# A fused attention and feed-forward kernel: the loop over its middle steps is written out, with constant waits

## The chip, the core and the metric

The kernel runs on one core of one Trainium2 chip. The core has five engines with an instruction stream of their own: TensorE (PE; its weight loads are PEld), VectorE (DVE), ScalarE (ACT), GpSimd (POOL) and SyncE (SP), which issues the DMAs here. The engines meet only through semaphores. The metric is the time of one execution in microseconds of the device. The median of three runs of the kernel before is 1227.69 us (1225.2 to 1227.72).

## What is computed

The input x is 4 x 1024 x 512 in float32. Two layers follow, each with a layer norm before and behind it and a residual sum:

```python
x = x + _layernorm(attn(_layernorm(x), W_qkv, W_out))
x = x + _layernorm(ffn(_layernorm(x), w_gate_up, w_proj))
```

The attention is a linear one, 16 heads of 32, elementwise with running sums over the sequence:

```python
q, k = phi(q), phi(k)                 # phi(x) = elu(x) + 1
out = q * cumsum(k * v) / (q * cumsum(k) + 1e-9)
out = (out @ W_out.T) * HD ** -0.5
```

The feed-forward layer quantizes its weights to three values per group of 64, and computes `rms_norm(silu(gate) * up) @ w_proj.T` with a hidden width of 2048.

## The kernel before, in words

The 4096 rows of x are cut into 8 chunks of 512 rows (NC = 8). The chunks go through a software pipeline: step s does the attention of chunk s and the feed-forward layer of chunk s - 1, so that TensorE always has matmuls of one of the two. `start()` of each engine is steps 0 and 1, with the weights' preparation between them. Then `run_steps` calls the engine's `step(s, Step(...))` for steps 2 to 8. `Step` holds the options of a step: odd or even (an odd step continues the running sums of the step before), attention or not, whether a further chunk follows, and the two special last steps (`early` for step 7, `last` for step 8).

Until the change, steps 2 to 5 run as an instruction loop of two rounds: a round is an even step `2 * i` and an odd step `2 * i + 1`, with i = 1 and 2 in a register. Each engine has its own copy of this loop, with its own head and its own branch at the end, and no barrier between the engines. Semaphores count upward through the whole kernel, so in the loop the value of a wait depends on i and is computed in a register ahead of the wait. Steps 6, 7 and 8 stand behind the loop, written out, with constant waits. Step 6 has the same options as steps 2 and 4.

In one step the order is this. TensorE runs twelve attention groups (`group`, L439, 12 matmuls each) for q, k and v, with the transposes of the feed-forward input (L450) before the last; then sixteen times gate and up (`gate_up`, L467) with the projection (L474) three behind; then the transposes of the next chunk (L409), the last projection, and the attention's output projection (`project_att`, L512). ScalarE reads the attention groups with Relu and Exp (L708, L709), and takes the silu of the gates (L739). VectorE runs the front of the step: it puts the features together (L1043, L1045), adds the residual (`add_ln2`, L1105), multiplies and sums (L1053, L1062, L1065), takes the norm's statistics (`stats`, L1007 to L1021), the reciprocals (L1076) and the low half of the feed-forward input (`x3_lo`, L1116), for which TensorE's first gate matmul waits. TensorE's fifth group waits for `add_ln2`, since it reuses its banks. GpSimd normalizes (L882, L896) and multiplies numerator and denominator (L869 to L874).

At the end of a step SyncE issues two transfers of 1 MB each: x of the next residual into x1 (L368), and the finished chunk from xn to the output (L369). Instructions themselves come through DMA queues as well: q8 and q14 in the profile.

Of the kernel before, what the change touches and what calls it, by code (L numbers as in the profile page):

```python
# [38 lines left out]
def sandwich_kernel(nc, x_in, w_qkv, w_out, w_gu, w_proj, out):  # L39
# [5 lines left out]
    NC = B * L // N  # L45
# [10 lines left out]
    with ctx:  # L56
# [256 lines left out]

        def run_steps(eng, step):

            with eng.Fori(1, NC // 2 - 1) as i:
                step(2 * i, Step(2))
                step(2 * i + 1, Step(3))
            for s in range(NC - 2, NC + 1):
                step(s, Step(s))  # L320

        block = ctx.enter_context(nc.Block())
# [2 lines left out]
        def _(sp):  # L325
# [54 lines left out]

            finish(1, Step(1))
            run_steps(sp, step)
            sp.wait_ge(stored, 16 * (NC - 1 + NT))

        @block.tensor
        def _(pe):
# [265 lines left out]
            pe.wait_ge(setup_done, 6)  # L652
            start()
            run_steps(pe, step)

        @block.scalar
        def _(act):
# [156 lines left out]

            start()
            run_steps(act, step)

        @block.gpsimd
# [450 lines left out]
```

## Time and profile before

| what | value |
|---|---|
| median of three runs | 1227.69 us (1225.2 to 1227.72) |
| the profiled execution | 1227.55 us |
| its span, first to last instruction | 1225.8 us |
| instructions | 14918 |
| TensorE / VectorE / ScalarE / GpSimd busy | 92% / 67% / 35% / 43% |
| mean granted TensorE clock | 0.965 |

The span falls into the start (about 310 us, weights and steps 0 and 1), five steps of about 135 us (2 to 6), and the two last ones. Times in the views are microseconds from the first instruction of the span. A stretch of a step is cut where TensorE's first L439 of that step begins.

### The profile page before, as it was taken

The numbers are of one execution on the slowest core, as the hardware profiler recorded it, in microseconds if no ns is written. First come the engines' busy times: TensorE is split into PE (matmuls) and PEld (weight loads), VectorE is DVE, ScalarE is ACT, GpSimd is POOL, SyncE is SP. The second block draws the span as 40 slices with busy tenths as digits, with TensorE's granted clock in tenths as the row PEclk, the third lists the DMA queues.
The fourth block names the chain that finished last, engine by engine and source line by source line (L and its number), as shares of the span: only waits on it lengthen the run. The fifth ranks groups of instructions, "written<-read, shape, count | busy, mean of one in ns | idle before, by whom it ended". The sixth has DMA issues, their size and how long they took to land. (4 is left out here: it accounts for less than half of the span.)

```text
span 1225.8 us, 14918 instructions
## 1 busy us (share of the span) xinstructions
PE 1127.8 (92%) x5288; PEld 745.9 (61%) x5288; DVE 815.8 (67%) x1203; ACT 432.5 (35%) x744; POOL 524.6 (43%) x466
## 2 busy tenths in 40 slices
PE   6759768878999999999989999999999999899997
PEld 5648534446855586557745686557845685566554
DVE  6999999994886268744686268734885278625423
ACT  5323444543234323431334323431344324333332
POOL 2556676673543335342443334342544253215322
PEclk9889868988999999999999999999999999999998
DMA  7201121300210021000210020000200020000000
GB/s 256 97 1 52 40 64 44 112 26 1 70 35 1 1 70 35 1 1 8 65 34 1 1 69 35 1 1 14 90 1 1 1 70 0 35 1 1 35 1 35
DMA packets 28031, 42.96 MB, mean 35 GB/s; under 512 B 1328, under 2 KB 9520, under 8 KB 27952
## 3 DMA queue, kind: packets, MB, share of 16 engines
q1 hardware_dynamic: 27952, 41.95, 10.3%
q8 instruction: 45, 0.74, 0.3%
q14 instruction: 34, 0.28, 0.1%
HBM read 33.55 MB, written 8.39 MB: 34 GB/s over the span
## 5 line engine op out<-in xcount | busy, mean ns | idle before, releaser
L467 PE MATMUL bank<-x3t,wgu_t 128*128 128x512 f16 x1792 | 415.2, 386 | 26.0 <-DVE ht L1127 13.7
L467 PEld LDWEIGHTS bank<-x3t,wgu_t 128*128 128x128 bf16 x1792 | 169.8, 99 | 248.1 <-issue 33.7
L905 POOL TENSOR_TENSOR acc<-acc,ht 128x512 f32<-128x512 f32 x120 | 154.0, 1284 | 348.8 <-ACT ht L758 348.7
L474 PE MATMUL bank<-wproj_t,xnt 128*128 128x512 f32 x1024 | 277.5, 415 | 6.8 <-DVE tr L1053 6.8
L474 PEld LDWEIGHTS bank<-wproj_t,xnt 128*128 128x128 f32 x1024 | 193.9, 190 | 56.7 <-DVE tr L1053 7.3
L1127 DVE TENSOR_TENSOR ht<-ht,bank 128x512 f32<-128x512 f32 x128 | 86.3, 674 | 182.2 <-PE bank L467 153.8
L439 PE MATMUL bank<-xnt,wqkv_hi 128*128 128x512 f32 x768 | 197.3, 400 | 10.4 <-DVE tr L1053 8.2
L439 PEld LDWEIGHTS bank<-xnt,wqkv_hi 128*128 128x128 f32 x768 | 146.3, 193 | 41.6 <-issue 9.4
L752 ACT ACTIVATE xnt<-ht 128x512 fp32r<-128x512 f32 x128 | 80.7, 631 | 232.1 <-DVE ht L1127 232.1
L1132 DVE TENSOR_TENSOR xnt<-ht,xnt 128x512 fp32r<-128x512 f32 x128 | 102.8, 803 | 70.5 <-ACT xnt L752 70.4
L869 POOL TENSOR_TENSOR tk<-tq,ts 128x512 f32<-128x512 f32 x32 | 65.5, 2048 | 141.2 <-DVE ts L1062 141.2
L758 ACT ACTIVATE ht<-ht 128x512 f32<-128x512 f32 x120 | 75.6, 630 | 127.7 <-DVE xnt L1132 127.7
L1076 DVE RECIPROCAL tk<-tk 128x512 f32<-128x512 f32 x32 | 106.8, 3338 | 10.5 <-POOL tk L872 10.5
L439 PE MATMUL bank<-xnt,wqkv_lo 128*128 128x512 f32 x384 | 103.5, 391 | 0.0
L739 ACT ACTIVATE ht<-bank 128x512 f32<-128x512 f32 x128 | 75.1, 587 | 45.3 <-PE bank L467 45.1
L439 PEld LDWEIGHTS bank<-xnt,wqkv_lo 128*128 128x128 f32 x384 | 73.1, 190 | 15.6
L512 PE MATMUL bank<-wout_hi,outt 128*128 128x512 f32 x256 | 67.8, 396 | 3.9 <-DVE outt L1090 3.9
L708 ACT ACTIVATE tr<-bank 128x512 f32<-128x512 f32 x32 | 19.1, 597 | 125.8 <-PE bank L439 112.1
L716 ACT ACTIVATE outt<-tr 128x512 fp32r<-128x512 f32 x32 | 20.2, 630 | 111.2 <-DVE tr L1084 111.2
L467 PE MATMUL bank<-x3t_last,wgu_t 128*128 128x512 f16 x256 | 57.5, 380 | 0.0
L512 PEld LDWEIGHTS bank<-wout_hi,outt 128*128 128x128 f32 x256 | 48.1, 190 | 14.4 <-issue 4.3
L1043 DVE SCALAR_TENSOR_TENSOR tq<-tq,tr 128x512 f32<-128x512 f32 x32 | 27.3, 852 | 27.1 <-ACT tq L709 18.1
(143 smaller groups left out, 1276.9 us busy)
## 6 DMA issues: line engine op xcount, KB each, us to landing
raw_q<-in_L_ffn_w_gate_up_dram SPq DMA_DIRECT2D x32, 256.0 KB, 2.8
xn<-in_L_attn_x_dram SPq DMA_DIRECT2D x7, 1024.0 KB, 5.1
x<-in_L_attn_x_dram SPq DMA_DIRECT2D x7, 1024.0 KB, 6.6
out_dram<-xn SPq DMA_DIRECT2D x7, 1024.0 KB, 8.5
raw_q<-in_L_ffn_w_proj_dram SPq DMA_DIRECT2D x16, 256.0 KB, 3.0
raw_a<-in_L_attn_W_qkv_dram SPq DMA_DIRECT2D x4, 768.0 KB, 8.5
xn<-in_L_attn_x_dram SPq DMA_DIRECT2D x4, 256.0 KB, 3.5
raw_out<-in_L_attn_W_out_dram SPq DMA_DIRECT2D x1, 1024.0 KB, 12.3
```

Of the source, the lines that this page charges most:

```text
L439: last = pe.matmul(bank[:], w[:, k, rows], xnt[:, part_x, k], start=(n == 0), stop=(n == 3 * KD - 1))
L467: last = pe.matmul(bank[:], wgu_t[:, k, first_row:first_row + P], x[:, part, k], start=(n == 0), stop=(n == 2 * KD - 1))
L474: last = pe.matmul(ps[4 + t][:], hid[:, part, k % HR, t * P:(t + 1) * P], wproj_t[:, k], start=(k == 0 and part == 0), stop=(k == MT - 1 a ...
L512: last = pe.matmul(bank[:], outt[:, part_o, k, t * P:(t + 1) * P], w[:, k], start=(n == 0), stop=(n == 3 * KD - 1))
L739: act.activation(ht[:, m % 2], ps[gate_bank(single, m)][:], ACT.Silu, scale=1.0 / SCALE3).then_inc(silu_done, 1)
L752: act.activation(hid[:, 0, m % HR], ht[:, m % 2], ACT.Copy).then_inc(h_hi, 1)
L758: act.activation(ht[:, m % 2], ht[:, m % 2], ACT.Square).then_inc(sq_done, 1)
L869: pool.tensor_tensor(tk[:, d], tq[:, d], ts[:, d], ALU.mult).then_inc(den_mul, 1)
L905: pool.tensor_tensor(acc[:], acc[:], ht[:, m % 2], ALU.add).then_inc(acc_done, 1)
L1076: dve.reciprocal(tk[:, d], tk[:, d]).then_inc(rec_done, 1)
L1127: dve.tensor_tensor(ht[:, m % 2], ht[:, m % 2], ps[gate_bank(single, m) + 1][:], ALU.mult).then_inc(h_done, 1)
L1132: dve.tensor_tensor(hid[:, 1, m % HR], ht[:, m % 2], hid[:].bitcast(F32)[:, 0, m % HR], ALU.subtract).then_inc(h_lo, 1)
```

## The change

`run_steps`, which all five engines call, loses its instruction loop. Python now writes out steps 2 to 8 one behind another, and the step number is a constant in each.

```diff
         def run_steps(eng, step):
 
-            with eng.Fori(1, NC // 2 - 1) as i:
-                step(2 * i, Step(2))
-                step(2 * i + 1, Step(3))
-            for s in range(NC - 2, NC + 1):
+            for s in range(2, NC + 1):
                 step(s, Step(s))
```

`Step(s)` for s = 2 to 5 gives the options that `Step(2)` and `Step(3)` gave in the loop. The order of the operations on each engine stays as it is.

## Rows read from the trace of the kernel before

**Rows 1.** The page, part 1: busy us, share of the span, instructions, by engine.

```profile
PE 1127.8 (92%) x5288; PEld 745.9 (61%) x5288; DVE 815.8 (67%) x1203; ACT 432.5 (35%) x744; POOL 524.6 (43%) x466
```

**Rows 2.** Busy by stretch, steps 2 to 6: length; five engines; PEclk, DMA share, GB/s.

```profile
310.23:445.17 134.94, 133.34 (x618) 88.34 (x617) 84.71 (x131) 46.46 (x78) 54.06 (x51) 1.00 0.08 24
445.17:580.33 135.16, 133.34 (x618) 88.16 (x616) 84.85 (x131) 46.46 (x78) 53.45 (x51) 1.00 0.07 24
580.33:719.75 139.42, 133.76 (x617) 88.36 (x617) 84.38 (x130) 46.47 (x78) 52.82 (x51) 1.00 0.07 24
719.75:854.88 135.13, 133.33 (x617) 88.33 (x616) 84.84 (x130) 46.47 (x78) 53.04 (x51) 1.00 0.07 24
854.88:989.57 134.69, 133.32 (x618) 88.36 (x617) 84.21 (x131) 46.47 (x78) 52.78 (x51) 1.00 0.08 24
```

**Rows 3.** The same view, fronts of steps 2, 3, 4, 6 and 7 (up to L467).

```profile
310.23:345.07 34.84, 34.57 (x161) 28.57 (x160) 27.94 (x46) 10.51 (x18) 17.87 (x18) 1.00 0.29 91
445.17:479.93 34.76, 34.56 (x161) 28.57 (x160) 27.82 (x46) 10.51 (x18) 17.12 (x18) 1.00 0.27 92
580.33:619.65 39.32, 35.00 (x161) 28.59 (x161) 27.61 (x46) 10.50 (x18) 16.64 (x18) 1.00 0.26 82
...
854.88:889.44 34.56, 34.56 (x162) 28.57 (x160) 27.62 (x46) 10.51 (x18) 16.50 (x18) 1.00 0.29 92
989.57:1024.30 34.73, 34.56 (x162) 28.57 (x160) 27.80 (x46) 10.50 (x18) 16.62 (x18) 1.00 0.19 61
```

**Rows 4.** The same view, the rest of steps 3, 4 and 6 (from L467 on).

```profile
479.93:580.33 100.40, 98.78 (x457) 59.59 (x457) 57.03 (x86) 35.95 (x60) 36.33 (x33) 1.00 0.00 1
619.65:719.75 100.10, 98.76 (x456) 59.77 (x457) 56.77 (x85) 35.96 (x60) 36.18 (x33) 1.00 0.00 1
...
889.44:989.57 100.13, 98.77 (x458) 59.79 (x458) 56.59 (x86) 35.96 (x60) 36.28 (x33) 1.00 0.00 1
```

**Rows 5.** Timeline of PE, steps 4 and 6: start, us, work [idle before <- releaser].

```profile
593.20 2.11 PE L439 MATMUL bank<-xnt,wqkv_hi 128*128 128x512 f32 x8 [1.70 <-DVE x L1105]
...
619.65 10.52 PE L467 MATMUL bank<-x3t,wgu_t 128*128 128x512 f16 x48 [2.62 <-DVE x3t L1116]
...
889.44 10.52 PE L467 MATMUL bank<-x3t,wgu_t 128*128 128x512 f16 x48
```

**Rows 6.** Timeline of DVE at the start of steps 4 and 6.

```profile
582.04 0.16 DVE L1021 TENSOR_SCALAR vec<-mv 128x4 f32<-128x4 f32 x1
591.19 0.69 DVE L1043 SCALAR_TENSOR_TENSOR tq<-tq,tr 128x512 f32<-128x512 f32 x1 [8.98 <-issue]
...
860.35 0.69 DVE L1043 SCALAR_TENSOR_TENSOR tq<-tq,tr 128x512 f32<-128x512 f32 x1 [3.58 <-ACT tq L709]
```

**Rows 7.** Timeline of ACT, step 4: the last exponential that L1043 and L1045 need.

```profile
586.59 0.59 ACT L709 ACTIVATE tk<-bank 128x512 f32<-128x512 f32 x1
```

**Rows 8.** Line L316, sequencers of DVE and PE: ns min/median/max, first to last start.

```profile
L316 DVEq FUSED_REGOPS  x2: 74/74/74, 312.0 to 588.8; - x2
...
L316 PEldq COMPARE_BRANCH  x2: 83/1828/3572, 576.4 to 850.9; - x2
...
L316 DVEq COMPARE_BRANCH  x2: 55/64/74, 582.1 to 856.6; - x2
```

**Rows 9.** DMA, 582.2 to 591.2 (step 4): packets, MB, share of 16 engines.

```profile
q1 hardware_dynamic: 977, 1.94, 67.7%
q14 instruction: 2, 0.02, 0.5%
```

**Rows 10.** DMA, the same stretch of step 6 (856.77 to 865.77), all its queues.

```profile
q1 hardware_dynamic: 982, 1.95, 68.6%
```

**Rows 11.** Waits of the whole trace: us in total, times, longest; DVE's row with issue.

```profile
DVE tq L1043 <- issue: 9.0, 1, 9.0
```

**Rows 12.** Timeline of DVE in the fronts of steps 2 and 6: L1013.

```profile
326.16 0.90 DVE L1013 TENSOR_SCALAR vec<-mv 128x4 f32<-128x4 f32 x1
...
871.03 0.38 DVE L1013 TENSOR_SCALAR vec<-mv 128x4 f32<-128x4 f32 x1
```

## The prediction
> **What bounds the kernel now.** I read the busy shares first: TensorE is busy for 1127.8 of 1225.8 us (92%) [rows 1], so time can only come out of the few stretches in which TensorE stands still. The diff touches the last seven of the eight steps behind the start, and of these only steps 2 to 5, which run in a loop of two rounds of two steps; steps 6, 7 and 8 are already written out behind it. So the second view is a table of one stretch for each step, cut where TensorE begins the step's first attention group (L439). Steps 2, 3, 5 and 6 take 134.94, 135.16, 135.13 and 134.69 us, and step 4 takes 139.42 [rows 2]. TensorE's granted clock is 1.00 in all five and its busy time is 133.3 to 133.8, so the clock has no part in it. Step 4 is the first step of the second round: it starts behind the only back edge that is taken. Step 6 is the same step (even, with the same options) without a loop, and so it is the measure of what the change makes of steps 2 and 4.
>
> The third view splits the steps at the first gate matmul (L467). Up to there step 4 takes 39.32 us and step 6 takes 34.56; after it the even steps agree within 0.03 [rows 3, 4]. The whole loss lies in the front part. There the timeline of TensorE shows two idle times in step 4, 1.70 us until VectorE's L1105 and 2.62 us until VectorE's L1116, where step 6 has none before its first gate matmul [rows 5]. So VectorE is late, and its own timeline says from where: its last small operation of step 3 begins at 582.04, and L1043, the first of step 4, begins at 591.19, after 8.98 us put down to "issue"; in step 6 the same L1043 waits 3.58 us, for ScalarE [rows 6]. ScalarE's exponentials of step 4 were done by 587.18 (586.59 plus 0.59) [rows 7], so they did not hold it to 591.
>
> The instructions of the loop's own line L316 say what did. VectorE's compare-and-branch lies at 582.1 and lasts 74 ns at most; the first instruction at the head of the loop runs at 588.8 [rows 8]. Between them VectorE's sequencer has nothing. In these 9 us the instruction queue q14 moves two packets, while the data queue q1 holds 67.7% of the DMA engines: the load of x1 and the store of the finished chunk leave just then [rows 9]. In the same stretch of step 6 the data traffic is as dense (68.6%) and no instruction packet stands in it [rows 10]. So I read the 8.98 us as a jump to code that has to be fetched again, behind 2 MB of data. It is the only "issue" row of VectorE in the whole trace [rows 11].
>
> **The change, part by part.** It removes the loop's head, its back edge and its exit on five engines, replaces each wait on a register by one on a constant, and each address that depends on the round by a fixed one. No engine operation, no DMA, no order of work and no buffer changes; nothing is moved past a queue, and no wait is added.
>
> (a) The back edge. VectorE's L1043 in step 4 comes 591.19 - 580.33 = 10.86 us after the step's start, in step 6 860.35 - 854.88 = 5.47 [rows 2, 6]: 5.39 later. The stall of 8.98 is therefore covered for 3.6 us by the wait for ScalarE that stands there anyhow, and TensorE loses less than the rest, since VectorE then finds its next inputs ready. What reaches TensorE is read directly: 139.42 - 134.69 = 4.73 us against step 6, 139.42 - 134.94 = 4.48 against step 2, which also runs in the loop but has no jump before it [rows 2]. I take 4.73, since step 6 is what step 4 becomes. Late next is ScalarE's first exponential, as in step 6; the x1 load runs in step 6 under the same traffic and delays nothing there.
>
> TensorE jumps too, and its compare-and-branch lasts 3.57 us [rows 8]. It costs nothing: its queued matmuls run on through it, and the step's L439 follow without a gap worth a row. ScalarE, GpSimd and SyncE jump inside waits that are longer. When the cover goes, the jumps have gone too.
>
> (b) The registers. Step 2 has no jump before it, but the register work of the loop; against step 6 it loses 134.94 - 134.69 = 0.25 us [rows 2], nearly all in the front part (34.84 against 34.56) [rows 3]. There VectorE's L1013 took 0.90 us instead of 0.38 in step 6 [rows 12], 0.52 more, from a collision with GpSimd that the alignment decides. In odd steps the front part of step 3 takes 34.76 and that of step 7, which is written out, 34.73 [rows 3]: 0.03. So: 0.25 for step 2 and 0.03 for each of steps 3 and 5, 0.31 in all. From below: nothing, if the 0.25 is only alignment. From above: the second part of step 3 takes 100.40 us and that of step 6 100.13 [rows 4]; if that were the loop and not the odd step's longer scans, two odd steps would give another 0.5.
>
> (c) The exit and the head. The exit falls through to the code behind it; step 6 follows it with the ordinary wait for ScalarE [rows 6], so it is worth nothing. The head's register moves lie in the same kind of wait.
>
> (d) Code length. Two steps more of code lie in a line. As many instructions as before are executed less the register work, and the loop's body was fetched in each round anyhow. Price: nothing, by the written-out stretches of this trace, where VectorE has no "issue" row at all [rows 11].
>
> The sum is 4.73 + 0.25 + 2 x 0.03 = 5.04 us. The profiled execution took 1227.55 us, 1.75 around its span of 1225.8, and lies 0.14 below the median of 1227.69. 1227.55 - 5.04 = **1222.5 us**.
>
> On (a) the Trainium skill has two sentences to weigh. Advanced Engine Details and Errata, under Control Flow Timing, gives a compare-and-branch about 108 ns. The branch instruction of VectorE in the trace agrees in size (74 ns at most); by that figure alone the two branches of the loop would be worth an estimated 0.2 us and the time would be 1227.3. Runtime: NRT & Kernel Launch, under Instruction fetch mechanics, says that a taken branch to code outside the fetched window waits for a DMA; the trace agrees with this one by the 6.7 us without an instruction and the two packets on q14.
>
> **The rivals.**
>
> No change (the branch is cheap, the stall is another's). The branch instruction itself lasts 74 ns [rows 8]; if the 8.98 us came from the DMA traffic at the step's start (some landing that the profile doesn't connect), written-out code would keep it, and only the 0.31 of (b) would go: 1227.2. For it: the stall lies exactly under the load and the store, 1.94 MB in 9 us [rows 9]. This is also where the first of the skill's sentences leads. Against it: steps 2, 3, 5, 6 and 7 issue the same two transfers at the same place and have no such row, and the gap lies between two instructions of L316, neither of which needs data. A kin of it is that one straight block of code has to be fetched in just such a stretch and is late: -5.04 + 4.73 gives the same 1227.2. Chance 0.09.
>
> Slower. VectorE's code now runs through four more boundaries of steps in a line, each under 67 to 69% of data traffic [rows 9, 10]. If a block of straight code is needed there and its packet queues behind the data as it did at the back edge, each miss costs 4.73. One such miss gives back the gain; from the second on the kernel is slower: 1222.5 + 2 x 4.73 = 1232.0. For it: the fetch behind the jump took over 6 us in this traffic. Against it: in all written-out parts of the trace, the start and steps 6 to 8, no such stall stands on VectorE [rows 11]. Chance 0.03.
>
> **How the numbers follow.** The forecast, the stall goes and nothing takes its place, has 0.88; the others have 0.09 and 0.03. Its own bounds: with 4.48 and nothing for registers 1223.1; with the further 0.5 of the odd steps 1222.0. Fixed code also shifts how VectorE meets GpSimd: four steps with a stretch of 0.52 [rows 12] would add 2.1, so 1224.6 at the worst. The runs of before reach 2.5 us below their median (1225.2), and the same spread below the forecast is 1220.0. So the range is 1220.0 to 1224.7; both rivals lie outside it. A measurement of this kernel can tell about 0.2% (2.5 us) from no change, so a time below 1225.2 is faster. Faster 0.88, same 0.09, slower 0.03.
>
> **What would show it right or wrong.** In the table of steps, step 4 falls to 134.5 to 135.2 us and the others move by less than 0.5. VectorE has no "issue" row over 1 us and its L1043 waits for ScalarE some 3.6 us in every step; TensorE's idle times of 1.70 and 2.62 us are gone. L316 has no compare-and-branch. Wrong in (a): step 4 stays at 139 without a branch. Wrong in (d): an "issue" row on VectorE or TensorE at another step, with a packet of q8 or q14 inside it. Wrong in (b): steps 2, 3 and 5 fall by a microsecond or more each.

## The result, and the profile after

The written-out kernel takes 1222.5 us in the median of eight runs (1221.94 to 1224.1), the kernel before 1226.7 in eight runs (1225.2 to 1227.72). The ratio is 0.9965, with a 95% interval of 0.9956 to 0.9974: faster by 0.35%. The profiled execution took 1222.95 us; that of before took 1227.55, so the two profiles differ by 4.60 us.

The table of steps of the kernel after answers to [rows 2]. The first column is the stretch, the second its length; the rest are the busy times of the five engines, the granted clock and the DMA share.

```profile
310.40:445.37 134.97, 133.33 (x618) 88.36 (x616) 84.50 (x130) 46.47 (x78) 54.07 (x51) 1.00 0.08 24
445.37:580.48 135.11, 133.32 (x617) 88.35 (x616) 84.66 (x130) 46.47 (x78) 53.05 (x51) 1.00 0.08 24
580.48:715.16 134.68, 133.32 (x617) 88.35 (x616) 84.21 (x130) 46.46 (x78) 52.77 (x51) 1.00 0.08 24
715.16:850.33 135.17, 133.30 (x617) 88.36 (x616) 84.72 (x130) 46.46 (x78) 54.07 (x51) 1.00 0.08 24
850.33:985.01 134.68, 133.32 (x617) 88.33 (x616) 84.21 (x130) 46.46 (x78) 52.77 (x51) 1.00 0.08 24
```

Step 4 went from 139.42 to 134.68, 4.74 us less. Steps 2, 3 and 5 went from 134.94, 135.16 and 135.13 to 134.97, 135.11 and 135.17: +0.03, -0.05 and +0.04, so nothing. Step 6 lost 0.01. The start, which the diff does not touch, ends at 310.40 instead of 310.23, 0.17 later. What stands behind step 6 took 1225.76 - 989.57 = 236.19 us and takes 1221.16 - 985.01 = 236.15. In sum -4.74 + 0.02 - 0.01 + 0.17 - 0.04 = -4.60: the difference of the profiles is step 4 and little else.

VectorE's timeline at the start of step 4 answers to [rows 6] (start, length, work, idle time before it and what ended it; L1040 is the old L1043). Below it, TensorE's first gate matmul of step 4 answers to the middle row of [rows 5].

```profile
582.20 0.16 DVE L1018 TENSOR_SCALAR vec<-mv 128x4 f32<-128x4 f32 x1
585.94 0.69 DVE L1040 SCALAR_TENSOR_TENSOR tq<-tq,tr 128x512 f32<-128x512 f32 x1 [3.58 <-ACT tq L706]
...
615.03 5.34 PE L464 MATMUL bank<-x3t,wgu_t 128*128 128x512 f16 x24
```

The 8.98 us of "issue" are gone. In their place stands the wait for ScalarE's exponential that every other step has, 3.58 us, and TensorE's gate matmul follows its last attention group without idle time.

One thing did not go. In step 2, GpSimd's fourth operation of L879 waits 0.22 us for nothing but its instruction and then takes 2.76 us instead of 0.69, as it runs into VectorE's scans. The timeline of GpSimd after:

```profile
318.72 2.04 POOL L879 TENSOR_SCALAR x<-x,vec 128x512 f32<-128x512 f32 x3 [5.07 <-DVE x L1102]
320.99 2.76 POOL L879 TENSOR_SCALAR x<-x,vec 128x512 f32<-128x512 f32 x1 [0.22 <-issue]
```

This row has constant waits, and step 2's front takes 34.84 us as it did with registers [rows 3]. A wait of the same kind, 0.25 us, stands in step 5 of the written-out kernel, whose whole length is within 0.06 us of step 3's: such a wait does not always reach TensorE.

### The profile page after: what moved, and what is told of

The parts are those of the page before. It is cut to its first block and busy times, and to the rows that moved or that the text cites. A ratio compares the mean times of both kernels' runs of the same rounds, so it can differ in the third digit from the quotient of the medians.

```text
span 1221.2 us, 14315 instructions
## 1 busy us (share of the span) xinstructions
PE 1122.8 (92%) x5288; PEld 743.1 (61%) x5288; DVE 815.0 (67%) x1203; ACT 432.5 (35%) x744; POOL 525.1 (43%) x466
## 5 line engine op out<-in xcount | busy, mean ns | idle before, releaser
L848 POOL TENSOR_TENSOR vecf<-vecf,columns 128x4 f32<-128x4 f32 x8 | 8.1, 1017 | 84.5 <-DVE vecf L1013 84.5
```

## The experiments

**Which engine's jump costs.** Two kernels split the loop between the engines. In the first, VectorE alone keeps the loop:

```diff
-            for s in range(2, NC + 1):
+            if eng is nc.vector:
+                with eng.Fori(1, NC // 2 - 1) as i:
+                    step(2 * i, Step(2))
+                    step(2 * i + 1, Step(3))
+            else:
+                for s in range(2, NC - 2):
+                    step(s, Step(s))
+            for s in range(NC - 2, NC + 1):
                 step(s, Step(s))
```

> VectorE alone keeps the loop of two rounds; the other four engines run the written-out steps. Theory (VectorE's back edge, whose code is fetched behind the transfers, is the whole loss): VectorE's L1043 of step 4 is again some 9 us late without a releaser, step 4 takes 139.4 us, the time is that of the kernel before, 1226.7. Rival (the loss is the sum of the jumps and register waits of all engines): step 4 falls by half or more, 1224 or less.

The second is the same with `eng is not nc.vector`:

> The reverse: VectorE is written out, the other four engines keep the loop. Theory: their jumps and register work lie under other work, step 4 takes 134.7 to 135.0 us, the time is that of the written-out kernel, 1222.5 (1222 to 1223.5). Rival (TensorE's branch of 3.57 us, or the register waits, count as well): 1224.5 or more.

With VectorE's loop alone the median is 1227.61 us, 1.0005 of the kernel before (0.9995 to 1.0014). With the loop on the four others it is 1222.85, 0.9964 (0.9952 to 0.9977). The row of step 4 and VectorE's waits of the first kernel:

```profile
580.28:719.74 139.46, 135.22 (x618) 89.39 (x616) 84.20 (x131) 46.48 (x78) 52.82 (x51) 0.99 0.08 23
...
594.00:598.00 4.00, 4.00 (x13) 3.09 (x12) 4.00 (x5) 0.06 (x1) 2.78 (x5) 0.57 0.00 0
...
DVE tq L1047 <- issue: 9.1, 1, 9.1
```

The middle row is a stretch of 4 us behind VectorE's stall. There the granted clock is 0.57 in the mean, so TensorE ran mostly at the lower of its two levels, 1.2 GHz; it had stood idle for 1.97 us until VectorE's L1109 just before. In the kernel before it had stood idle for 1.70 us, and the same stretch has a clock of 1.00. So TensorE is busy longer in this step 4 (135.22 us against 133.76), and yet the step is as long: its next wait for VectorE, before the first gate matmul, is shorter (0.94 us against 2.62). In these two kernels it is how late VectorE is that sets the loss, whichever way TensorE spends it.

The row of step 4 and TensorE's branch in the second:

```profile
580.80:715.66 134.86, 133.46 (x617) 88.42 (x617) 84.31 (x129) 46.47 (x78) 52.83 (x51) 1.00 0.07 24
...
L317 PEldq COMPARE_BRANCH  x2: 83/1888/3692, 576.7 to 846.8; - x2
```

The whole loss comes with VectorE's jump. TensorE's branch of 3.69 us stands in the second kernel, and its step 4 is within 0.2 us of the written-out one. The rivals (the sum of all jumps; TensorE's branch counts) fall.

**What the stall is made of: the data traffic.** The loop stays, and the two transfers at the end of steps 3 and 5 are cut to a quarter (`light` is true in these two steps; the kernel leaves out the rest of the data):

```diff
+                if light:
+                    sp.dma_start(x1[:, 0:1], x_ch[s][:, 0:1]).then_inc(xres_loaded, 16)
+                    sp.dma_start(out_ch[s - 1][:, 0:1], xn[:, 0:1]).then_inc(stored, 16)
+                    return
                 if do.att and not do.early:
                     sp.dma_start(x1[:], x_ch[s]).then_inc(xres_loaded, 16)
```

> The kernel before, loop and all, but the two transfers at the end of the odd steps 3 and 5 (the load of the residual and the store of the chunk) move a quarter of their rows each; the rest of these loads and stores is left out. Theory (the code fetch behind the jump waits behind the 2 MB of data): the fetch comes early, VectorE's stall of 9 us falls to 4 us or less, which the wait for ScalarE covers, and step 4 takes 134.7 to 135.7 us; 1222 to 1223.5 with the loop still in place. Rival (a jump costs its 6.7 us of refetch whatever else moves): step 4 stays at 139, 1226.5.

The median is 1223.8 us (0.9971, 0.9961 to 0.9981), 0.3 above the range that the theory gave, and step 4 takes 135.89, 0.2 above its range. The row of step 4, VectorE's timeline, and the head of the loop and the branch on VectorE:

```profile
579.92:715.81 135.89, 133.36 (x618) 88.37 (x618) 84.35 (x131) 46.46 (x78) 52.77 (x51) 1.00 0.04 13
...
581.64 0.16 DVE L1025 TENSOR_SCALAR vec<-mv 128x4 f32<-128x4 f32 x1
587.30 0.69 DVE L1047 SCALAR_TENSOR_TENSOR tq<-tq,tr 128x512 f32<-128x512 f32 x1 [5.50 <-ACT tk L713]
...
L316 DVEq FUSED_REGOPS  x2: 74/74/74, 311.7 to 584.9; - x2
L316 DVEq COMPARE_BRANCH  x2: 55/64/74, 581.6 to 852.7; - x2
```

The view names ScalarE here, whose exponentials ended in this time, but L1047 comes 1.9 us later than in a step without a jump (7.38 us behind the step's start against 5.46): the jump still shows. The idle time fell from 8.98 to 5.50 us, not to 4 or less. So the three quarters of the traffic that are gone were 3.5 us of the stall. The other 5.5 stay with the quarter that is left, and two code packets still come; no run has this jump without any traffic. The two parts of the stall differ. From the branch to the head of the loop it took 3.3 us (581.6 to 584.9), against 6.7 under the whole traffic; from the head to the first engine instruction 2.4 us in both kernels (584.9 to 587.30, and 588.8 to 591.19 [rows 6, 8]).

**What the stall is made of: the place of the code.** Two code packets came behind the jump [rows 9], and L1043 ran behind the second. The kernel before, with VectorE's code moved by 40 instructions:

```diff
             def start():
+                for _ in range(40):
+                    own_instruction(dve)
                 stats_x(0)
```

> The kernel before, loop and all, with 40 semaphore instructions ahead of VectorE's first work, so that its loop's code lies 40 instructions later. In the kernel before two code packets came behind the jump, 2.4 us apart, and L1043 ran behind the second only. Theory (the loop's head lies a few instructions ahead of the end of a code block, so that two blocks have to come before L1043): moved, one packet is enough, the stall of 9.0 falls to 6 to 7 us, step 4 takes 136.5 to 137.5 us, the time is 1224 to 1225.5. Rival (the place of the head plays no part): step 4 stays at 139.4 us, 1227.

The profiled execution took 1223.68 us, with a stall of 4.74 and a step 4 of 135.17; one code packet lies in the stall, with the data at 98.6% of the DMA engines. VectorE's timeline, the head of its loop, then the DMA view of 582.2 to 587.2:

```profile
582.20 0.16 DVE L1021 TENSOR_SCALAR vec<-mv 128x4 f32<-128x4 f32 x1
587.10 0.69 DVE L1043 SCALAR_TENSOR_TENSOR tq<-tq,tr 128x512 f32<-128x512 f32 x1 [4.74 <-issue]
...
L316 DVEq FUSED_REGOPS  x2: 74/77/80, 312.1 to 587.0; - x2
...
q1 hardware_dynamic: 805, 1.62, 98.6%
q14 instruction: 1, 0.01, 0.4%
```

The stall is shorter than expected, 4.74 instead of 6 to 7. The 2.4 us from the head to L1043 are gone (587.0 to 587.10); that is the second block. But the first packet came sooner as well, the head running 4.8 us behind the branch instead of 6.7, and the theory has no reason for that. The median of ten runs is 1225.64 (0.9991, 0.9981 to 1.0001), above the range of 1224 to 1225.5: the other executions took longer than the profiled one, and the interval reaches to no gain at all. So the profiled execution shows that here one block was enough and what the second had cost; a gain in the mean is not shown.

**The same jump elsewhere.** VectorE's loop is cut in the middle of the hidden tiles (`first` and `last` bound the tiles of a step, and `CUT` is 8):

```diff
-            run_steps(dve, step)
+            step(2, Step(2), last=CUT)
+            with dve.Fori(1, NC // 2 - 1) as i:
+                step(2 * i, Step(2), first=CUT)
+                step(2 * i + 1, Step(3))
+                step(2 * i + 2, Step(2), last=CUT)
+            step(NC - 2, Step(NC - 2), first=CUT)
+            for s in range(NC - 1, NC + 1):
+                step(s, Step(s))
```

> All engines loop as before, but VectorE's loop is cut elsewhere: half of step 2 is written out ahead of it, and a round runs from the ninth hidden tile (m = 8) of an even step to the eighth of the next even step, so its one taken jump lies in the middle of step 4's hidden tiles, where no load or store runs and TensorE is three tiles behind. Theory: the jump costs 2 to 3 us of VectorE's time there, covered by its idle time between tiles; step 4 takes 134.7 to 135.5 us and the time is 1222 to 1223.5. Rival (the jump costs TensorE some 4.7 us wherever it stands): 1226.5.

The median is 1223.03 us (0.9964, 0.995 to 0.9978), step 4 takes 134.87. The loops are all there. VectorE's timeline at its jump, the whole DMA traffic from there to L1128 (656.35 to 659.4), and step 4:

```profile
656.26 0.69 DVE L1133 TENSOR_TENSOR xnt<-ht,xnt 128x512 fp32r<-128x512 f32 x1 [0.69 <-ACT xnt L753]
659.40 0.69 DVE L1128 TENSOR_TENSOR ht<-ht,bank 128x512 f32<-128x512 f32 x1 [2.45 <-issue]
...
q14 instruction: 1, 0.01, 0.7%
...
579.53:714.40 134.87, 133.45 (x617) 88.45 (x617) 84.27 (x129) 46.48 (x78) 52.42 (x51) 1.00 0.08 24
```

The jump costs VectorE 2.45 us here, with one code packet and nothing else on the queues, and TensorE none of it: step 4 is as long as in the kernel in which VectorE alone is written out (134.86).

**A jump without a fetch.** The written-out kernel with short loops at the place of the old jump:

```diff
+                if do.next and s > 2:
+                    with dve.Fori(0, 8):
+                        own_instruction(dve)
                 if do.att:
```

> The written-out kernel, with a loop of eight rounds around one semaphore instruction on VectorE at the head of steps 3 to 6 (s > 2 with a chunk to follow): 28 jumps back to code that was just run, at the very place of the old back edge. Theory (a jump is cheap, only the fetch of code costs): a round lasts 0.15 to 0.4 us, the eight together under the 3.6 us that VectorE waits for ScalarE there, and the time is 1222 to 1223.5. Rival (a taken jump empties what was fetched, whatever its target): each round takes microseconds, 28 of them over 60 us in all, 1280 or more.

The median is 1223.32 us (0.9964, 0.995 to 0.9978). A round takes 0.36 us (eight branches from 582.56 to 585.07 in step 4), and a branch 56 ns. The first work behind the loop waits for ScalarE as it does without it:

```profile
L1166 DVEq COMPARE_BRANCH  x32: 50/56/62, 447.4 to 855.3; - x32
...
586.12 0.69 DVE L1040 SCALAR_TENSOR_TENSOR tq<-tq,tr 128x512 f32<-128x512 f32 x1 [3.58 <-ACT tq L706]
```

**Four jumps in place of one.** VectorE loops over one step (the written-out steps of the other engines, and steps 7 and 8, are not shown):

```diff
+            if eng is nc.vector:
+                with eng.Fori(2, NC - 1) as i:
+                    step(i, Step(3))
```

> VectorE loops over steps 2 to 6 in five rounds of one step, each with the code of an odd step (left out: the restart of the running sums in steps 2, 4 and 6); the other engines are written out. Four taken jumps at four step boundaries instead of one. Theory (each jump behind which code has to be fetched under the transfers costs what the one did): four times 4.7 and three longer scans of 0.4, 1222.5 + 18.8 + 1.2 = 1242. Rival (a round of one step is short enough to stay in what is fetched, so nothing is fetched again): 1223 to 1225. Second rival (the one jump was an accident of its place): anything between, with unequal steps.

The theory as it was put expected 1242 and fell; the first rival holds: 1224.15 us (0.9972, 0.9961 to 0.9984). The steps behind the four jumps, then the second jump: the first work behind it, and the DMA queues from the branch to there (580.95 to 584.7):

```profile
444.15:579.22 135.07, 133.31 (x618) 88.33 (x617) 84.72 (x130) 46.48 (x78) 53.14 (x51) 1.00 0.07 24
579.22:714.28 135.06, 133.31 (x617) 88.33 (x616) 84.71 (x130) 46.47 (x78) 53.15 (x51) 1.00 0.07 24
714.28:849.43 135.15, 133.31 (x618) 88.35 (x616) 84.81 (x130) 46.48 (x78) 54.21 (x51) 1.00 0.07 24
849.43:984.51 135.08, 133.31 (x617) 88.37 (x616) 84.73 (x130) 46.47 (x78) 53.16 (x51) 1.00 0.07 24
...
584.67 0.69 DVE L1046 SCALAR_TENSOR_TENSOR tq<-tq,tr 128x512 f32<-128x512 f32 x1 [3.57 <-ACT tq L712]
...
q1 hardware_dynamic: 411, 0.84, 80.1%
```

The round has 226 instructions of VectorE's stream besides its branch, the round of two steps before had 430. No packet of q14 lies between any of these jumps and the L1046 behind it; the head of the loop runs 0.3 us behind the branch, where it took 6.7 before. So it is not the jump that costs, it is whether the code at its target has to come again. To show that by length alone, the round was made longer, with the same jumps at the same places:

```diff
                     if m == 8 and do.next:
                         stats_x(s + 1)
+                    if do.next and 2 <= m < 14:
+                        for _ in range(12):
+                            own_instruction(dve)
```

> The five-round loop of VectorE over one step (left out: the restart of the running sums in steps 2, 4 and 6), with 144 semaphore instructions added to each round, twelve behind each of the hidden tiles 2 to 13. The loop of one step without them had 226 instructions in a round and no code packet behind its jumps; this one has some 370. Theory (the code of 226 instructions was still there, a longer round is not and is fetched again under the transfers): L316's successor shows one or two code packets behind each of the four jumps, VectorE is 2.4 to 4.7 us late in TensorE's view at each, 1224 + 10 to 19 = 1234 to 1243. Rival (a loop of one step jumps cheaply for another reason): 1224 to 1225.

The same addition to the written-out kernel is the control:

> The written-out kernel with the same 144 semaphore instructions in each of steps 2 to 6 on VectorE, as the control of the kernel with the long round. Theory: twelve of them take 1 to 2 us between tiles in which VectorE waits for TensorE anyway, and straight code of any length is fetched ahead, so 1222.5 to 1224. Rival (the added instructions themselves delay TensorE, or more code blocks in a line stall VectorE): 1227 or more, with idle time of TensorE in the hidden tiles or at a step's front.

The long round takes 1243.4 us, 1.0139 of the kernel before (1.0122 to 1.0156) and 0.4 above the theory's range; the long straight code takes 1222.23 (0.9965, 0.9954 to 0.9976). The steps of the long round behind its jumps, VectorE's waits on "issue", and the DMA view from the second jump to L1046 (586.77 to 596.2):

```profile
445.69:585.04 139.35, 135.14 (x617) 88.79 (x616) 85.37 (x130) 46.47 (x78) 52.66 (x51) 0.99 0.07 24
585.04:725.10 140.06, 135.23 (x618) 89.37 (x617) 85.40 (x130) 46.47 (x78) 52.67 (x51) 0.99 0.08 23
725.10:865.56 140.46, 135.06 (x618) 89.34 (x617) 85.47 (x131) 46.47 (x78) 53.73 (x51) 0.99 0.07 23
865.56:1005.27 139.71, 135.12 (x618) 88.77 (x616) 85.38 (x130) 46.47 (x78) 52.68 (x51) 0.99 0.08 24
...
DVE tq L1046 <- issue: 36.3, 4, 9.6
...
q1 hardware_dynamic: 994, 1.97, 65.3%
q14 instruction: 2, 0.02, 0.4%
```

The four steps together take 559.58 us against 540.36 in the short round: 19.22, or 4.8 for each jump, and the stalls are 36.3 / 4 = 9.1 us each, with two code packets. That is the price and the stall of the one jump of the kernel before, four times over. A part of it is lost at the lower clock, as where VectorE alone loops: TensorE is busy for some 135.1 us in each of these steps at a mean clock of 0.99, against 133.3 at 1.00. The added instructions alone cost the kernel nothing. In the straight code VectorE has seven waits on "issue" in the hidden tiles, 5.9 us together and 1.4 the longest, at the added instructions, and none at a step's front.

**The 0.28 us of step 2.** The written-out kernel with GpSimd's code moved by 40 instructions:

```diff
             def start():
+                for _ in range(40):
+                    own_instruction(pool)
                 norm_x(0)
```

> The written-out kernel with 40 semaphore instructions ahead of GpSimd's first work. In both kernels GpSimd's fourth normalization of step 2 waits 0.2 to 0.3 us for nothing but its instruction, and step 2's front takes 34.84 us against 34.55 in steps 4 and 6. Theory (a boundary of GpSimd's code blocks lies there, and has nothing to do with registers): the wait leaves step 2, whose front takes 34.55 us and the whole step 134.7; the span falls by 0.3 or another step gets the 0.3. Rival (step 2 is slower for what the start leaves behind): its front stays at 34.84.

Steps 2 and 6, and GpSimd's timeline in step 6:

```profile
311.08:445.77 134.69, 133.33 (x618) 88.35 (x616) 84.22 (x130) 46.47 (x78) 52.79 (x51) 1.00 0.08 24
850.67:985.64 134.97, 133.33 (x617) 88.36 (x616) 84.49 (x131) 46.48 (x78) 54.05 (x51) 1.00 0.08 24
...
859.00 2.04 POOL L879 TENSOR_SCALAR x<-x,vec 128x512 f32<-128x512 f32 x3 [5.08 <-DVE x L1104]
861.26 2.76 POOL L879 TENSOR_SCALAR x<-x,vec 128x512 f32<-128x512 f32 x1 [0.22 <-issue]
```

Step 2 falls to 134.69 and step 6 rises to 134.97: the 0.28 us have moved to another step with the code. They belong to the place of GpSimd's instructions, not to registers. One execution, 1224.3 us, says nothing on the total.

## Why the prediction was right, and where not

(a) **The back edge** was right in place and size. It was priced at 4.73 us and step 4 lost 4.74. The measure that gave it, the step of the same kind that was already written out, is what makes it close; that it fits to 0.01 in one execution of each kernel is luck, as the executions of one kernel differ by 2 us and more. Late next is ScalarE's exponential, with 3.58 us, as in that step. The priced cause holds by its parts: VectorE alone (1227.61 against 1222.85), a fetch and not a jump (short and long round, 19.22 us apart). "Behind 2 MB of data" was too simple: with a quarter of the data 5.50 of the 8.98 us stay, and the second code block is a part of its own, 2.4 us.

(b) **The registers** were the step that failed. They were priced at 0.31 us, and steps 2, 3 and 5 together changed by 0.02. Step 2's 0.25 against step 6 was put down to the loop because step 2 ran in it; the text named a collision with GpSimd that alignment decides, and still counted it as a gain. The runs show it in the written-out kernel as well, and moving with GpSimd's code. The lower bound, nothing, was the true value, and the greater length of the odd steps (135.11 and 135.17 us after, against 134.68) is the odd step's own.

(c) **Exit and head** were worth nothing, as step 6 shows (134.69 and 134.68).

(d) **Code length** cost nothing, and 144 instructions more in each step still cost nothing (1222.23). "The loop's body was fetched in each round anyhow" holds for this round of 430 instructions, not for one of 226.

**The sum.** Without (b) it would have been 1227.55 - 4.73 = 1222.8 for the profiled execution, which took 1222.95, with the start 0.17 later. That the median lies exactly on the 1222.5 of the prediction is luck, two small errors that cancel: the median of before over eight runs is 1226.7, 0.85 under the profiled execution from which the sum was made, and the medians differ by 4.2 us (3.2 to 5.4 by the interval) and not 5.0. Behind the start stand seven steps, 2 to 8, not the eight that the text counts; no term hangs on that.

**The rivals.** "No change, another's stall" falls: the written-out kernel issues the same two transfers in each step, and VectorE has no stall. "Slower, by straight code that is fetched late" falls with the control of the long straight code. The Trainium skill's figure in Advanced Engine Details and Errata, Control Flow Timing (about 108 ns for a compare-and-branch) is twice the branch instruction itself (56 ns in the short loops) and under a third of a whole short round (0.36 us); the measurement decides. What a jump costs is of this order only where the code at its target is still there. The Trainium skill, in Runtime: NRT & Kernel Launch, Instruction fetch mechanics, has a taken branch wait for a fetch where its target is outside the window; the runs agree. For most engines the same section of the Trainium skill has room for 512 instructions in blocks of 256. On the block the measurement decides. A packet of q14 is 0.28 MB / 34, some 8 KB; by the Trainium skill's 64 bytes for an instruction (16 KiB for 256) that is an estimated 128 instructions. The trace of the written-out kernel agrees: a packet comes when VectorE has run 192, 319, 446, 574 and 703 instructions of its stream, one for each 128. The head of the old loop is the 447th, right at such a place, as the experiment with the moved code supposed. How many blocks VectorE keeps is not shown. Rounds of 370 and 430 were fetched again though they are shorter than 512, but they began at the end of a block, and in straight code the next block is fetched ahead of its use, so a part of the room may hold code behind the round; these runs do not contradict the 512.

## What to carry to other kernels

A taken back edge costs by the code that has to come again, not by the branch: look for a wait on "issue" with code packets inside it, at the first instruction of the second round, and on the engine that is late, not on every engine. Three cures gave 1222.5, 1223.0 and 1224.2 us here: write the loop out, cut it where that engine has idle time and the DMA queues are empty, or make the round short enough to stay (this last kernel leaves out the restart of the running sums). When a stage is priced by its twin, ask of every remaining difference of tenths whether it belongs to the change at all; an accident of code alignment goes on living in the new kernel.

## What was not expected of the hardware

A round of 226 VectorE instructions jumped back four times without a code packet, while rounds of some 370 and of 430 were fetched again at each jump, at 9 us of stall under the transfers. TensorE's own branch of 3.3 to 3.8 us in each kernel in which TensorE loops cost nothing, since its queued matmuls ran on. And straight code isn't quite free of its blocks: the 0.22 us that GpSimd waited between two of its operations moved with its code, and cost TensorE 0.28 in an even step.
